# A six-layer windowed-attention and feed-forward kernel: layers in a hardware loop, the output added in a stage of its own, the softmax exponential first in ScalarE's step

## The chip, the cores and the metric

One core of one Trainium2 chip. The metric is device time in microseconds of one execution. Names of engines are those of the profile: PE is TensorE, PEld its weight loads, DVE VectorE, ACT ScalarE, POOL GpSimd, SP SyncE, which only issues transfers here.

## What is computed

The input is 16 sequences of 256 tokens with 128 features (4,096 tokens, float32). The reference, cut to what matters:

```
x = x + attn1(layernorm(x))                 # 16 heads of 8, windows of 64
y = layernorm(x)
for i in range(6):                          # DEPTH
    y = attn_layer(shift_tokens(y), ...) + y   # 16 heads of 64, window 32 and the one before it
    y = ffn_layer(shift_tokens(y), ...) + y    # 128 -> 2 x 341, gelu gate, -> 128
out = x + y
```

`attn_layer` normalizes q and k of each head, rotates them with tables, takes a softmax over 64 keys per query and projects back to 128 features. `ffn_layer` has a layer norm ahead of it. The last line matters here: the result of the six layers is added to x, the stream of the first attention.

## The kernel before, in words

**First stage.** 32 tiles of 128 tokens go through the first attention. `X1` keeps x as token rows. `xT` keeps the normalized stream turned, features on the partitions, and the six layers work on `xT` in place. At its end the four computing engines meet once (`meet(e, 1)`): each drains, counts one semaphore up, and waits for all four.

**The six layers.** Work goes in steps of one block of 128 tokens, 32 blocks a layer (`NBLOCKS`), two to a sequence. Every engine runs its own function once a step: `step_pe`, `step_act`, `step_dve`, `step_pool`, `step_sp`. A function holds the stages of several blocks at once, since the work is a software pipeline: in step t it takes q, k and v of block t (`pl.has(0)`), turns and scores block t-1 (`has(1)`), does the softmax of t-2, the weighted sum and output projection of t-3, and updates `xT` with block t-4. The feed-forward part of a sequence follows in steps 5 to 11 behind it, half of it in even steps (`b == 0`) and half in odd ones (`b == 1`); so two steps, a pair, are the unit that repeats: 96 pairs in all.

`steps` writes this out in Python: 12 steps (`DRAIN`), then for each of six turns 32 more. The last turn (`pl.last`) leaves out what lies past the last block. Between engines there are only semaphore waits. Their values come from `blocks`, `seqs` and `layers`, which add `pl.times(n)`, that is the turn times n, to a constant; with the turns written out each value is a plain number.

**Order on the engines.** Each engine takes its instructions in program order, and so an instruction that waits holds up all behind it. What the change touches, in the order of one step before:

- PE: q projection of t; transposes of the weights P of block t-3 into the pair of banks `PC` (they wait for `weighed` and `x_updated`); k projection; transposes of q of t-1 into `PC` (they wait for `scaled` and `pT_kept`); weighted sum of t-3 (128 small matmuls); v projection; transposes of k; feed-forward matmuls; scores of t-1 (`s_done`); output projection of t-3 (`y_done`).
- ACT: squares of q (L820); copy of the turned weights out of `PC` (`PT`, L823); exponential of t-2 (L827); squares of k (L832); copies of q, o, v, k; feed-forward activations.
- DVE: maximum of the scores (L990); in even steps the update of `xT` (L986); subtraction of the maximum (L997, `shifted`); in odd steps the update here; rotation of q (L960, L964, waits for the squares), sums of squares, rotation of k, mask into `PB`, sums, softmax denominator (L1023), feed-forward parts.

**The output.** In the last turn, two steps behind the last feed-forward update of a sequence (`seq(13)`), PE turns that sequence's 256 columns of `xT` back with two transposes (L748), DVE adds them to `X1` (L1039), and SP stores 128 KB for each sequence (L1217).

Of the kernel before, what the change touches and what calls it, by code (L numbers as in the profile page):

```python
# [8 lines left out]
ALU = mybir.AluOpType  # L9
# [23 lines left out]
HTILE = [(0, 128), (128, 128), (256, HID - 256)]  # L33
DRAIN = 12
NEG = 3.0e38
# [32 lines left out]
def build(nc, x_in, w_first, wqkv, wo, qkscale, fw1, fw2, vectors, c_rot, c_small, out):  # L68
    ctx = ExitStack()
    with ctx:  # L70
# [3 lines left out]
        def sem(name):  # L74
# [80 lines left out]
                                 "stored", "opened", "o_t", "o_sum", "zeroed",  # L155
# [7 lines left out]
        def give_ahead(e):  # L163
            e.sem_inc(S["phase"], PHASE_AHEAD)
            e.sem_inc(S["x_done"], SEQS)
# [444 lines left out]
        def steps(e, step):  # L610

            pl = Place(e, 0)
            for t in range(DRAIN):
                step(e, pl.at(t))
            for turn in range(DEPTH):
                pl = Place(e, turn, turn == DEPTH - 1)
                for t in range(DRAIN, DRAIN + NBLOCKS):
                    step(e, pl.at(t))

# [19 lines left out]
        def step_pe(e, pl):  # L639
# [4 lines left out]
            if pl.has(0):  # L644
# [12 lines left out]
                if pl.last and pl.seq(14) is not None:  # L657
                    e.wait_ge(S["o_sum"], pl.seq(14) + 1)
# [81 lines left out]
            q = pl.seq(13)  # L740
            if pl.last and q is not None:
                e.wait_ge(S["x_done"], seqs(pl, "x_done", SEQS + q, 1))
                if pl.has(0):
                    e.wait_ge(S["rotated"], blocks(pl, "rotated", 0, 2))
                elif q:
                    e.wait_ge(S["o_sum"], q)
                for h in range(BLOCKS):
                    last = tr(bank0[:, LEN + h * P:LEN + (h + 1) * P], xT[:, q * LEN + h * P:q * LEN + (h + 1) * P])  # L748
                last.then_inc(S["o_t"], 1)
# [62 lines left out]
        def step_act(e, pl):  # L812
            t, r, b, now = pl.t, pl.t % RING, pl.t % BLOCKS, pl.t % 2
            one, other = projections(t)
            bank0, bank1, bank2 = feed_banks(t)
            if pl.has(0):
# [7 lines left out]
            if pl.has(2):  # L824
                e.wait_ge(S["shifted"], blocks(pl, "shifted", 2, 1))
                rows = Sx[:, now, :, :, :].rearrange("p a w k -> p (a w k)")
                A_.activation(rows, rows, ACT.Exp).then_inc(S["exp_done"], 1)  # L827
# [125 lines left out]
        def step_dve(e, pl):  # L953
# [29 lines left out]
            def update_x():  # L983
                if pl.has(4):
                    e.wait_ge(S["y_done"], blocks(pl, "y_done", 4, 1))
                    V_.tensor_tensor(xT[:, pl.columns(4)], PC[:, 0:P], xT[:, pl.columns(4)], ALU.add).then_inc(S["x_updated"], 1)  # L986

# [3 lines left out]
            if b == 0:  # L991
                update_x()
            if pl.has(2):
# [5 lines left out]
            if b == 1:  # L999
                update_x()  # L1000
# [34 lines left out]
            q = pl.seq(13)  # L1035
            if pl.last and q is not None:
                e.wait_ge(S["o_t"], q + 1)
                new = X1[:, q * BLOCKS:(q + 1) * BLOCKS, :]
                V_.tensor_tensor(new, new, h3(bank0[:, LEN:2 * LEN], P), ALU.add).then_inc(S["o_sum"], 1)  # L1039
# [142 lines left out]

        def clear(dve):
# [11 lines left out]
        def _(sp):  # L1195
# [19 lines left out]
            for q in range(SEQS):  # L1215
                sp.wait_ge(S["o_sum"], q + 1)
                sp.dma_start(o[:, q * BLOCKS:(q + 1) * BLOCKS, :], X1[:, q * BLOCKS:(q + 1) * BLOCKS, :]).then_inc(S["stored"], 16)  # L1217
            sp.wait_ge(S["stored"], 16 * SEQS)

        @block.gpsimd  # L1220
        def _(pool):
# [10 lines left out]
            steps(pool, step_pool)  # L1232

        @block.scalar
        def _(act):
# [10 lines left out]
            steps(act, step_act)  # L1246

        @block.vector
        def _(dve):
            prepare(dve)  # L1250
            first_stage(dve, first_dve)
            meet(dve, 1)
            clear(dve)
            steps(dve, step_dve)

        @block.tensor
        def _(pe):
# [5 lines left out]
            steps(pe, step_pe)  # L1263

# [40 lines left out]
```

## Time and profile before

| what | value |
|---|---|
| time, median of 3 runs | 3303.15 us (3299.31 to 3314.26) |
| the profiled execution: its own time | 3314.26 us |
| its span, first to last instruction | 3312.4 us |
| instructions | 123078 |
| busy: PE, PEld, DVE, ACT, POOL | 95%, 83%, 85%, 77%, 79% |
| mean granted PE clock | 0.977 of full speed |

The profiled execution took 1.9 us more than its span and is the slowest of the three runs, 11.1 us above their median.

In the rows of a timeline the columns are start, duration, engine, line of the kernel, operation, tile written and tiles read with their shapes; "x3" is three instructions merged into one row, and a bracket at the end is the idle time of that engine before it and what ended it. Starts and durations are in us. Line 207 is the helper through which all matmuls go, line 210 the one for all transposes, so PE's work is told apart by tiles.

### The profile page before, as it was taken

The page shows a single profiled execution, that of the slowest core. Times are in us where ns is not written, and L with a number is a line of the kernel's source. Part 1 is how long each engine was busy: PE and PEld are TensorE (multiplying, and loading weights), DVE is VectorE, ACT ScalarE, POOL GpSimd, SP SyncE. Part 2 cuts the span into 40 slices and gives each one's busy share as a digit, 9 for nine tenths or more (in the row PEclk, how much of TensorE's full clock was granted, in tenths as well). Part 3 has the DMA queues.
Part 4 walks back from the last instruction along what each step waited for, and adds up shares of the span by engine and source line. Part 5 has one row for each costly group of instructions (what it writes and reads, how often), then busy time and mean ns, then how long its engine had stood idle before and what let it go on. Part 6 is the DMA issues. An engine that isn't in the chain of part 4 may idle for free.

```text
span 3312.4 us, 123078 instructions
## 1 busy us (share of the span) xinstructions
PE 3145.3 (95%) x52802; PEld 2738.7 (83%) x52802; DVE 2809.6 (85%) x3751; ACT 2550.6 (77%) x3699; POOL 2622.3 (79%) x2593
## 2 busy tenths in 40 slices
PE   7978999999999989999989999999999999999997
PEld 4647888888888878888878888888888888888886
DVE  7968888888888888888888888888888888888884
ACT  6756788777877878887878888878878777777875
POOL 6658888878878878888878888888888787878883
PEclk9989999999999999999999999999999999999997
DMA  2001111111211111121101111111111111111111
GB/s 65 2 10 37 60 38 37 34 34 41 64 37 34 41 32 42 37 63 35 41 28 47 37 58 40 34 34 43 40 58 40 33 35 39 38 34 34 41 34 37
DMA packets 57868, 129.81 MB, mean 39 GB/s; under 512 B 11120, under 2 KB 33264, under 8 KB 56560
## 3 DMA queue, kind: packets, MB, share of 16 engines
q1 hardware_dynamic: 57328, 121.94, 12.6%
q8 instruction: 421, 6.90, 0.9%
q14 instruction: 119, 0.97, 0.1%
HBM read 19.17 MB, written 2.10 MB: 6 GB/s over the span
## 4 chain that ended last, share of the span: by engine, by line
PE 90%; issue 4%; ACT 3%; POOL 2%; DVE 2%; DMA 0%; POOLq 0%; DVEq 0%; SPq 0%; ACTq 0%
PE pair L207 72%; PE pair L210 17%; POOL sq L395 0%; ACT qT L842 0%; ACT PT L823 0%; DVE wq_l L950 0%; DVE VB L317 0%; ACT sq L820 0%; ACT kT L859 0%; ACT oT L847 0%; POOL wq_l L950 0%; DVE qk L313 0%; ACT sq L832 0%; ACT VA L855 0%; ACT wq_h L920 0%
## 5 line engine op out<-in xcount | busy, mean ns | idle before, releaser
L1100 POOL TENSOR_TENSOR qk<-qk,ts 128x1024 f32<-128x1024 f32 x384 | 910.5, 2384 | 138.9 <-DVE ts L964 130.7
L1079 POOL TENSOR_TENSOR qk<-qk,rn 128x1024 f32<-128x1024 f32 x384 | 727.4, 1915 | 15.0
L960 DVE TENSOR_TENSOR qk<-pair,tab 128x1024 f32<-128x1024 f32 x384 | 468.5, 1220 | 271.4 <-ACT sq L820 265.8
L820 ACT ACTIVATE sq<-pair 128x1024 f32<-128x1024 f32 x192 | 197.0, 1026 | 455.4 <-PE pair L207 455.4
L207 PE MATMUL pair<-wq_h,xs_h 128*128 128x512 f32 x1154 | 516.4, 448 | 22.3 <-POOL xs_l L934 7.9
L1111 POOL TENSOR_TENSOR Sx<-Sx,rden 128x1024 f32<-128x1024 f32 x192 | 365.2, 1902 | 172.5 <-DVE rden L1026 172.5
L964 DVE TENSOR_TENSOR ts<-pair,tab 128x1024 f32<-128x1024 f32 x384 | 466.6, 1215 | 0.0
L207 PE MATMUL pair<-wq_h,xs_l 128*128 128x512 f32 x1152 | 465.1, 404 | 0.7 <-issue 0.6
L207 PE MATMUL pair<-wq_l,xs_h 128*128 128x512 f32 x1152 | 464.2, 403 | 0.3 <-issue 0.2
L968 DVE TENSOR_REDUCE ss<-sq 128x16 f32<-128x1024 f32 x384 | 464.2, 1209 | 0.0
L210 PEld LDWEIGHTS pair<-small,qk 128*128 128x128 f32 x3072 | 354.8, 144 | 84.2 <-issue 50.8
L210 PE MATMUL pair<-small,qk 128*128 128x128 f32 x3072 | 413.5, 279 | 6.6 <-POOL qk L1079 5.1
L207 PE MATMUL pair<-kT,qT 128*64 128x64 f32 x12288 | 400.4, 223 | 8.5 <-ACT kT L859 5.3
L207 PEld LDWEIGHTS pair<-kT,qT 128*64 128x64 f32 x12288 | 374.0, 138 | 41.1 <-issue 41.1
L207 PE MATMUL pair<-PT,VA 64*64 64x32 f32 x12288 | 379.8, 219 | 21.9 <-issue 21.9
L207 PE MATMUL pair<-PT,VB 64*64 64x32 f32 x12288 | 380.8, 221 | 17.3 <-issue 14.9
L842 ACT ACTIVATE qT<-pair 64x1024 f32<-64x1024 f32 x384 | 389.8, 1015 | 7.1 <-PE pair L210 4.7
L207 PE MATMUL pair<-oT,wo_sb 128*128 128x128 f32 x3072 | 393.7, 281 | 0.0
L207 PEld LDWEIGHTS pair<-PT,VB 64*64 64x64 f32 x12288 | 330.5, 135 | 53.7 <-issue 53.7
L207 PEld LDWEIGHTS pair<-oT,wo_sb 128*128 128x128 f32 x3072 | 357.4, 191 | 12.9
L207 PEld LDWEIGHTS pair<-PT,VA 64*64 64x64 f32 x12288 | 333.3, 135 | 20.2 <-issue 20.2
L981 DVE COPY pair<-small 128x1024 f32<-128x1024 f32 x192 | 235.8, 1228 | 66.3 <-ACT oT L847 62.4
(127 smaller groups left out, 6711.8 us busy)
## 6 DMA issues: line engine op xcount, KB each, us to landing
VB<-VA SPq DMA_DIRECT2D x192, 384.0 KB, 3.5
VB<-VA SPq DMA_DIRECT2D x96, 128.0 KB, 3.4
wq_raw<-wqkv SPq DMA_DIRECT2D x6, 1536.0 KB, 8.5
xf<-xT SPq DMA_DIRECT2D x96, 64.0 KB, 1.9
xf<-xT SPq DMA_DIRECT2D x96, 63.8 KB, 2.0
wo_sb<-wo SPq DMA_DIRECT2D x6, 512.0 KB, 3.7
X<-x_in SPq DMA_DIRECT2D x4, 512.0 KB, 7.1
out<-X SPq DMA_DIRECT2D x16, 128.0 KB, 2.0
```

What stands on the lines that cost most here:

```text
L207: return T_.matmul(out, lhsT, rhs, start=start, stop=stop, **k)
L210: return T_.transpose(out, in_, ident if idn is None else idn)
L820: A_.activation(sq[:, 0, :], one[:, :], ACT.Square).then_inc(S["squared"], 1)
L842: last = A_.activation(qT[rows, :, :, odd * WIN:(odd + 1) * WIN], PC[rows, :].rearrange("p (a w q) -> p a w q", a=PAIRS, w=4), ACT.Copy)
L960: V_.tensor_tensor(h3(qk[:, now, kind, :], DH), h3(source[:, :], DH), rep(tab[:, 2 * kind, b, :], HEADS, DH), ALU.mult)
L964: V_.tensor_tensor(ts[:, kind, :].rearrange("p (h a c) -> p h a c", **halves), swapped, sines, ALU.mult).then_inc(S["rotated"], 1)
L968: V_.tensor_reduce(ss[:, kind * HEADS:(kind + 1) * HEADS], h3(sq[:, kind, :], DH), axis=AX.X, op=ALU.add).then_inc(S["summed"], 1)
L981: V_.tensor_copy(h3(PB[:, :], P), rep(mask[:, bb * P:(bb + 1) * P], PAIRS, P)).then_inc(S["masked"], 1)
L1079: G_.tensor_tensor(x, x, bc(rn[:, then, kind * HEADS:(kind + 1) * HEADS], HEADS, DH), ALU.mult).then_inc(S["scaled"], 1)
L1100: G_.tensor_tensor(qk[:, now, kind, :], qk[:, now, kind, :], ts[:, kind, :], ALU.add).then_inc(S["added"], 1)
L1111: G_.tensor_tensor(x, x, bc(rden[:, now, :], HEADS, KEYS), ALU.mult).then_inc(S["weighed"], 1)
```

## The change

Three things change.

- `steps` runs the turns 0 to 4 in a hardware loop (`Fori`) of 32 steps on each engine; the 12 first steps and the last turn stay written out. In the loop the turn is a register, and so every semaphore value of `blocks`, `seqs`, `layers` and `shifted_rows`, and the address of each weight load from HBM, is worked out from a register.
- In a step, ACT's exponential moves from behind the copy of `PT` to the front, ahead of the squares of q. On DVE the update of `xT` comes behind the subtraction of the maximum in every step, where it stood ahead of it in even steps.
- The output part of the last turn goes. Behind the last step all four engines meet a second time, and then eight groups of 512 tokens go, in a hardware loop, through a copy on ACT out of `xT`, four transposes on PE into one bank, and one addition on DVE; SP stores 256 KB for each group.

```
         def steps(e, step):
...
-            for turn in range(DEPTH):
-                pl = Place(e, turn, turn == DEPTH - 1)
+            with e.Fori(0, DEPTH - 1) as i:
+                pl = Place(e, i)
                 for t in range(DRAIN, DRAIN + NBLOCKS):
                     step(e, pl.at(t))
+            pl = Place(e, DEPTH - 1, True)
+            for t in range(DRAIN, DRAIN + NBLOCKS):
+                step(e, pl.at(t))
...
         def step_pe(e, pl):
-                if pl.last and pl.seq(14) is not None:
-                    e.wait_ge(S["o_sum"], pl.seq(14) + 1)
...
-            q = pl.seq(13)
-            if pl.last and q is not None:
-                e.wait_ge(S["x_done"], seqs(pl, "x_done", SEQS + q, 1))
-                if pl.has(0):
-                    e.wait_ge(S["rotated"], blocks(pl, "rotated", 0, 2))
-                elif q:
-                    e.wait_ge(S["o_sum"], q)
-                for h in range(BLOCKS):
-                    last = tr(bank0[:, LEN + h * P:LEN + (h + 1) * P], xT[:, q * LEN + h * P:q * LEN + (h + 1) * P])
-                last.then_inc(S["o_t"], 1)
...
         def step_act(e, pl):
+            if pl.has(2):
+                e.wait_ge(S["shifted"], blocks(pl, "shifted", 2, 1))
+                rows = Sx[:, now, :, :, :].rearrange("p a w k -> p (a w k)")
+                A_.activation(rows, rows, ACT.Exp).then_inc(S["exp_done"], 1)
             if pl.has(0):
                 e.wait_ge(S["q_done"], blocks(pl, "q_done", 0, 1))
...
                 A_.activation(PT[:, :, :].rearrange("p a q -> p (a q)"), PC[:, :], ACT.Copy).then_inc(S["pT_kept"], 1)
-            if pl.has(2):
-                e.wait_ge(S["shifted"], blocks(pl, "shifted", 2, 1))
-                rows = Sx[:, now, :, :, :].rearrange("p a w k -> p (a w k)")
-                A_.activation(rows, rows, ACT.Exp).then_inc(S["exp_done"], 1)
...
         def step_dve(e, pl):
-            if b == 0:
-                update_x()
-            if pl.has(2):
                 e.wait_ge(S["maxed"], blocks(pl, "maxed", 2, 1))
...
-            if b == 1:
-                update_x()
+            if pl.has(4):
+                e.wait_ge(S["y_done"], blocks(pl, "y_done", 4, 1))
+                V_.tensor_tensor(xT[:, pl.columns(4)], PC[:, 0:P], xT[:, pl.columns(4)], ALU.add).then_inc(S["x_updated"], 1)
...
-            q = pl.seq(13)
-            if pl.last and q is not None:
-                e.wait_ge(S["o_t"], q + 1)
-                new = X1[:, q * BLOCKS:(q + 1) * BLOCKS, :]
-                V_.tensor_tensor(new, new, h3(bank0[:, LEN:2 * LEN], P), ALU.add).then_inc(S["o_sum"], 1)
...
+        FT1 = banks[0:2]
+        NT = GROUP // P
+        area = flat(qk[:, :, :, :]).rearrange("p (n c) -> p n c", c=GROUP)
+        o_in = area[:, 0, :]
+        def finish(e, who):
+            with e.Fori(0, GROUPS) as i:
+                if who == "act":
+                    e.wait_ge(S["o_t"], i + 1)
+                    A_.activation(o_in, xT[:, bass.ds(i * GROUP, GROUP)], ACT.Copy).then_inc(S["o_copied"], 1)
+                if who == "pe":
+                    e.wait_ge(S["o_copied"], i + 1)
+                    e.wait_ge(S["o_sum"], i + 1)
+                    for t in range(NT):
+                        last = tr(FT1[0][:, t * P:(t + 1) * P], o_in[:, t * P:(t + 1) * P])
+                    last.then_inc(S["o_t"], 1)
+                if who == "dve":
+                    e.wait_ge(S["o_t"], i + 2)
+                    V_.tensor_tensor(X1[:, bass.ds(i * NT, NT), :], X1[:, bass.ds(i * NT, NT), :],
+                                     h3(FT1[0][:, :], P), ALU.add).then_inc(S["o_sum"], 1)
...
-            for q in range(SEQS):
-                sp.wait_ge(S["o_sum"], q + 1)
-                sp.dma_start(o[:, q * BLOCKS:(q + 1) * BLOCKS, :], X1[:, q * BLOCKS:(q + 1) * BLOCKS, :]).then_inc(S["stored"], 16)
-            sp.wait_ge(S["stored"], 16 * SEQS)
+            for i in range(GROUPS):
+                sp.wait_ge(S["o_sum"], i + 2)
+                sp.dma_start(o[:, i * NT:(i + 1) * NT, :], X1[:, i * NT:(i + 1) * NT, :]).then_inc(S["stored"], 16)
+            sp.wait_ge(S["stored"], 16 * GROUPS)
...
             steps(pe, step_pe)
+            meet(pe, 2)
+            finish(pe, "pe")
```

`meet(e, 2)` stands behind `steps` on PE, ACT, DVE and POOL alike, `finish` on the first three. `o_t` and `o_sum` are counted up by one at the start, so that no wait in the new loop is against zero.

## Rows read from the trace of the kernel before

**Rows 1.** The page: busy time by engine, and the chain that ended last.

```profile
PE 3145.3 (95%) x52802; PEld 2738.7 (83%) x52802; DVE 2809.6 (85%) x3751; ACT 2550.6 (77%) x3699; POOL 2622.3 (79%) x2593
...
PE 90%; issue 4%; ACT 3%; POOL 2%; DVE 2%; DMA 0%; POOLq 0%; DVEq 0%; SPq 0%; ACTq 0%
```

**Rows 2.** Who waited for whom, whole span: total us, times, longest.

```profile
ACT sq L820 <- PE pair L207: 455.4, 191, 4.0
DVE qk L960 <- ACT sq L820: 265.8, 186, 6.6
...
DVE pair L981 <- ACT oT L847: 62.4, 114, 5.5
...
PE pair L207 <- issue: 41.2, 43, 1.5
...
POOL rnt L1119 <- POOL rnt L1116: 38.4, 197, 0.2
```

**Rows 3.** Timeline of an odd step.

```profile
985.86 1.23 DVE L990 TENSOR_REDUCE mx<-pair 128x16 f32<-128x1024 f32 x1
...
987.12 1.22 DVE L997 TENSOR_TENSOR Sx<-pair,mx 128x1024 f32<-128x1024 f32 x1
...
988.26 0.28 DVE L986 TENSOR_TENSOR xT<-pair,xT 128x128 f32<-128x128 f32 x1
...
989.24 1.02 ACT L820 ACTIVATE sq<-pair 128x1024 f32<-128x1024 f32 x1 [2.02 <-PE pair L207]
...
990.16 1.02 ACT L823 ACTIVATE PT<-pair 128x1024 f32<-128x1024 f32 x1
990.29 1.23 DVE L960 TENSOR_TENSOR qk<-pair,tab 128x1024 f32<-128x1024 f32 x1 [1.75 <-ACT sq L820]
...
991.06 1.06 ACT L827 ACTIVATE Sx<-Sx 128x1024 f32<-128x1024 f32 x1
...
991.32 1.07 PE L210 MATMUL pair<-small,qk 128*128 128x128 f32 x8
992.01 1.03 ACT L832 ACTIVATE sq<-pair 128x1024 f32<-128x1024 f32 x1
```

**Rows 4.** Timeline of the even step behind it.

```profile
1000.54 2.05 PE L207 MATMUL pair<-oT,wo_sb 128*128 128x128 f32 x16
...
1001.47 1.21 DVE L990 TENSOR_REDUCE mx<-pair 128x16 f32<-128x1024 f32 x1
...
1002.83 1.22 DVE L997 TENSOR_TENSOR Sx<-pair,mx 128x1024 f32<-128x1024 f32 x1
...
1003.83 1.03 PE L210 MATMUL pair<-small,Sx 128*128 128x128 f32 x8
1004.02 1.02 ACT L820 ACTIVATE sq<-pair 128x1024 f32<-128x1024 f32 x1 [2.79 <-PE pair L207]
...
1004.95 1.02 ACT L823 ACTIVATE PT<-pair 128x1024 f32<-128x1024 f32 x1
...
1006.11 1.06 PE L210 MATMUL pair<-small,qk 128*128 128x128 f32 x8
```

**Rows 5.** Timeline near the end: two waits that PE meets there.

```profile
3243.15 1.02 ACT L823 ACTIVATE PT<-pair 128x1024 f32<-128x1024 f32 x1 [3.70 <-PE pair L210]
...
3244.32 1.06 PE L210 MATMUL pair<-small,qk 128*128 128x128 f32 x8 [1.21 <-ACT PT L823]
```

**Rows 6.** The page: one of two instruction queues: packets, MB, share of time.

```profile
q8 instruction: 421, 6.90, 0.9%
```

**Rows 7.** Timeline of the last microseconds.

```profile
3308.13 0.48 DVE L1033 SCALAR_TENSOR_TENSOR xT<-pair,vec_b,xT 128x256 f32<-128x256 f32 x1 [3.02 <-PE pair L207]
...
3309.09 0.66 PE L210 MATMUL pair<-small,xT 128*128 128x128 f32 x2 [1.00 <-DVE X L1039]
3309.78 0.42 DVE L1039 TENSOR_TENSOR X<-X,pair 128x256 f32<-128x256 f32 x1 [0.84 <-PE pair L210]
```

**Rows 8.** Transfers over the whole span: KB each, us to landing.

```profile
out<-X SPq DMA_DIRECT2D x16, 128.0 KB, 2.0
```

More of the change, by code:

```diff
@@ L33 @@
 HTILE = [(0, 128), (128, 128), (256, HID - 256)]
+GROUP = 2 * LEN
 DRAIN = 12
+GROUPS = TOKENS // GROUP
 NEG = 3.0e38
@@ L154, in build @@
         S = {n: sem(n) for n in (*STEP, *PER_SEQ, *LOADS, *PARTS, *ONCE, *FIRST, "xf0", "xf1", "vb0", "vb1", "vb2", "vb3", "phase",
-                                 "stored", "opened", "o_t", "o_sum", "zeroed",
+                                 "stored", "opened", "o_copied", "o_t", "o_sum", "zeroed",
                                  "cleared", "waited")}
@@ L163, in give_ahead @@
         def give_ahead(e):
+            for n in ("o_t", "o_sum"):
+                e.sem_inc(S[n], 1)
             e.sem_inc(S["phase"], PHASE_AHEAD)
@@ L981, in write_mask @@
                 V_.tensor_copy(h3(PB[:, :], P), rep(mask[:, bb * P:(bb + 1) * P], PAIRS, P)).then_inc(S["masked"], 1)
[L983 to L986, printed above, removed]
             if pl.has(2):
@@ L1232, in _ @@
             steps(pool, step_pool)
+            meet(pool, 2)
         @block.scalar
@@ L1246, in _ @@
             steps(act, step_act)
+            meet(act, 2)
+            finish(act, "act")
         @block.vector
@@ L1254, in _ @@
             steps(dve, step_dve)
+            meet(dve, 2)
+            finish(dve, "dve")
         @block.tensor
```

## The prediction

> **What bounds the kernel now.** I read the page first. PE is busy 95% of the span and makes up 90% of the chain that ended last [rows 1]: what lengthens the time is what stops PE, or adds to it. The waits come next. ACT idles 2.4 us a step for the q projection and DVE 1.4 us a step for ACT's squares [rows 2]; these cost nothing as long as PE runs on. Then the timeline of one pair of steps tells how much air each handoff to PE has.
>
> In the odd step DVE starts the maximum at 985.86, subtracts at 987.12, updates `xT` at 988.26; ACT squares q at 989.24, copies `PT` at 990.16 until 991.18, and PE starts the q transposes at 991.32 [rows 3]. Those transposes write the banks that the copy reads. In the even step the output projection, which follows the scores, starts at 1000.54, but DVE gets to the maximum only at 1001.47, 0.9 us late: it is still at the layer norm of the step before [rows 4]. From there squares at 1004.02, `PT` at 1004.95 until 1005.97, q transposes at 1006.11. Near the end of the kernel, where PE does wait for this copy, it starts 0.15 us after the copy ends (3244.17 to 3244.32) [rows 5]; in both steps above it starts 0.14 us after. So the chain maximum, squares, `PT`, q transposes has no air in either step. What is put into it shows in the time.
>
> **Reordering on ACT and DVE.** The exponential (1.06 us, with 0.95 us from its start to the next start on ACT) now stands at the head of the chain and needs the subtraction.
> Odd step: the subtraction ends at 988.34, the exponential can start near 988.38 (a handoff of 0.04 us is my estimate, from the 0.03 us between the ends and starts of [rows 7]), the squares at 989.33 in place of 989.24. Loss 0.09 us.
> Even step: without the update ahead of it the subtraction starts 1.26 us after the maximum (as in [rows 3]), at 1002.73, and ends at 1003.95. Exponential 1003.99, squares 1004.94, `PT` 0.92 us later at 1005.86 until 1006.88, q transposes at 1007.03. Before: 1006.11. Loss 0.92 us.
> The update itself now starts 1.14 us after the subtraction, at 1003.87, ends at 1004.15, and the P transposes that wait for it start near 1004.22 in place of 1003.83. That 0.4 us lies inside the 0.92, not on top.
> Is the loss made up within a pair? Squares and q transposes are as far apart as before (2.09 us), so DVE stands to PE as it did, and from the odd step's rotation at 990.29 to the even step's maximum at 1001.47 DVE works almost without a break; it will be as late next time. ACT gains nearly 1 us behind the squares of q, which can only take the 0.09 back. So 0.92 us a pair, 96 pairs, 88 us. PE has halts that nothing in the trace explains, 43 of them, 41.2 us [rows 2]; one that falls between the odd squares and the even scores lets DVE catch up. With about half of 43 placed so, some 14 us come off (my choice): **74 us**. Bounds: 0, if all is absorbed, and 1.01 x 96 = 97 us.
>
> **The hardware loop.** Before, no value is worked out on the chip, so no row shows a register addition. I count the waits of the code: PE has 23 in an even step and 24 in an odd one. In the loop each needs its sum first. The nearest row for one more small instruction of a sequencer: POOL's L1119 starts 38.4/197 = 0.195 us after L1116 ends, with one wait and one plain count-up between them [rows 2]. So one costs between nothing and 0.195 us where it isn't covered; I take 0.065 us, a third, as the gap holds the handoff and two small instructions. An addition ahead of a wait that still blocks is free. What counts are those behind the wait that ends last: in the critical circle of a pair about five on ACT and DVE (`summed` ahead of the squares, `qkT_done` and `added` ahead of the rotation, one in the layer norm, `pT_done` ahead of the subtraction), and on PE about three in the even step, where one group of matmuls follows at once on another. 8 x 0.065 = 0.52 us a pair; the loop holds 80 pairs: **42 us**. Bounds: 0, and all 23 of PE's even step with the five at 0.13 us, 28 x 0.13 x 80 = 291 us. I stay near the lower end, since PE is handed 52802 matmuls and as many loads and is seldom found without work [rows 1].
> The page Advanced Engine Details and Errata of the Trainium skill (section Engine Queue Depths) gives TensorE a queue of 64 instructions; by that PE's three would be covered too and the term would be 26 us.
>
> Then the way back: five rounds, four jumps back, on every engine, in the middle of a layer where nothing covers them. PE's unexplained halts last 41.2/43 = 0.96 us [rows 2]; a transfer of 128 KB lands in 2.0 us [rows 8]. A jump costs PE at least 0, and I take three times the halt, 2.9 us, for code that has to be fetched anew and a pipeline that must find its pace: **12 us**. Upper bound 4 x 8 = 32 us, four transfers one behind the other.
> An instruction queue fetched 6.90 MB in 421 pieces, 16 KB each [rows 6]: code streams in pieces all along. The page Runtime: NRT & Kernel Launch (section Instruction fetch mechanics) says that this works ahead only in sequence, and that a taken branch out of the window stops for a fetch; if a loop were free of this, the sum would be 12 us smaller. This is the rule that speaks against the change; no run so far shows a branch.
>
> **The output.** Removed: PE's two transposes per sequence. Eight cost 1.03 to 1.07 us, so two cost 0.26 us of PE for some 12 sequences, 3 us; in the drain PE waits anyway. DVE's 16 additions lay in its idle time in part; I give nothing for them.
> Added, behind the last update of `xT`, which ends at 3308.61: now 3.8 us follow until the end of the span (3312.4) [rows 7]. Then: the meeting, estimate 0.5 us; the first copy on ACT. Its 512 columns have no row; half of the 1.06 us of a 1024-wide one and, as a fixed part, 0.1 is 0.63. Per group: four transposes at the pace of PE here, where two take 0.66 us [rows 7]: 1.1 to 1.3, I take 1.1; DVE's addition of 512 columns, between 0.42 (256) and 1.22 (1024) [rows 3, 7]: 0.69; two handoffs, 0.03 [rows 7] and 0.15 [rows 5]: 1.97 us. ACT's next copy hides beside DVE's addition. Eight groups 15.8 us. The last store, 256 KB against 128 KB in 2.0 us (end of the addition 3310.20 to 3312.4: 2.2): 2.6 us. Sum 0.5 + 0.7 + 15.8 + 2.6 = 19.6, less 3.8 and 3: **13 us**. Bounds 10 and 20 (register additions and the branch in each round).
>
> **Sum.** 74 + 42 + 12 + 13 = 141 us. Against the profiled execution (3314.26 us, span 3312.4) that is 3455 and 3453; the median of the runs is 3303.15, so the predicted time is **3444 us**, +4.3%.
>
> **Rivals.**
> *The reordering is absorbed.* DVE idles 1.4 us a step for ACT, and if the halts or the slower loop push PE back, the late maximum isn't late any more. For it: 0.9 us of lateness is all there is. Against: DVE's idle time lies ahead of the rotation, which moves along. Then 3303 + 67 = 3370 us.
> *PE's sequencer becomes the bound.* Additions in all of PE's even step uncovered: 74 + 291 + 12 + 13 = 390, or 3693 us; with half of them, about 3548. For it: the weighted sum and the scores are bursts of very short matmuls. Against: a queue must run empty before it counts.
> *Not slower.* ACT has the exponential behind it earlier and so copies `oT` earlier; DVE waited 62.4 us for that [rows 2]. If this shortened DVE's way from the odd rotation to the even maximum by 0.92 us, the loss would be gone, and if all 62.4 us came back, 3303 + 67 - 62 = 3308 us, no change. It decides from 0.9 us a pair on; in the odd step of the rows DVE has hardly 0.1 us of such idle time.
>
> **How the numbers follow.** Forecast (3400 to 3490) 0.66, absorbed 0.18, sequencer 0.12, not slower 0.04. The range takes the least of the first three, 10 + 40 + 0 = 50 us, half of the reordering's price and a free loop, and at the top the sequencer rival with half of its additions and some way on: 3350 to 3590. A measurement of this kernel tells about 0.5%, 16.5 us, from no change. Chances: faster 0.02, same 0.03, slower 0.95.
>
> **What the profile after would show.** PE waiting for ACT's `PT` copy about 0.8 us in nearly every even step, and nothing like it in odd ones; the q transposes 5.56 us after the maximum in even steps (4.64 before); DVE's update behind the subtraction; near 0.5 us a pair more in the looped turns than in the last one; a tail of 8 groups, 2 us each. Wrong it would be if looped turns and the last turn ran alike, if even steps kept 4.64 us, or if PE showed gaps inside its bursts.

## The result, and the profile after

| | before | after |
|---|---|---|
| median of the runs compared | 3305.47 us (3299.31 to 3314.26, 4 runs) | 3430.18 us (3414.51 to 3433.66, 4 runs) |
| profiled execution, its span | 3314.26 us, 3312.4 us | 3419.42 us, 3417.6 us |

The ratio is 1.0366, 95% interval 1.0326 to 1.0407: slower by 125 us, where the prediction had 141. The page of the kernel after, its parts that answer to [rows 1] and [rows 6], and its row of the output's stores that answers to [rows 8]:

```profile
span 3417.6 us, 126620 instructions
PE 3167.5 (93%) x52802; PEld 2724.6 (80%) x52802; DVE 2817.6 (82%) x3743; ACT 2579.9 (75%) x3707; POOL 2625.9 (77%) x2593
...
q8 instruction: 432, 7.08, 0.9%
...
PE 47%; DVE 21%; issue 15%; POOL 11%; ACT 5%; POOLq 0%; DVEq 0%; DMA 0%; ACTq 0%; SPq 0%
...
out<-X SPq DMA_DIRECT2D x8, 256.0 KB, 2.3
```

No engine has much more work: PE is busy 22 us more and ACT 29 us, in a span 105 us longer. What changed is the chain. PE made up 90% of it; now it is 47%, and DVE, POOL and "issue" (waiting for nothing that the profile shows) have taken the rest. The waits of the kernel after, in total us, times, longest, beside [rows 2]:

```profile
ACT Sx L814 <- DVE Sx L984: 412.4, 192, 9.9
DVE qk L955 <- ACT sq L819: 361.3, 192, 6.6
...
PE pair L211 <- issue: 63.1, 55, 3.2
PE pair L214 <- DVE xT L988: 61.2, 51, 9.1
...
PE pair L214 <- ACT PT L822: 4.5, 9, 1.4
```

ACT's idle time ahead of the squares (455.4 us before) now stands ahead of the exponential, 412.4 us, and DVE waits for the squares 361.3 us instead of 265.8. PE halts without a named cause 55 times instead of 43, and the longest such halt is 3.2 us instead of 1.5. And PE waits 61.2 us for DVE's update of `xT`. Five of these 51 waits, 9.14 us each and 45.7 us together, are the places where a layer begins and its weights are prepared (the first at 742.10 us, the last at 2831.64). The kernel before stands still at the same five places, for 5.07 to 7.68 us and 28.2 us together, but its view names no releaser there:

```profile
PE pair L210 <- issue: 30.0, 8, 7.7
```

New in the steps are the short ones, some 45 of about 0.3 us. The copy of `PT`, which the prediction named, holds PE by name only 9 times.

An even step of the kernel after, to be laid beside [rows 4] (start, duration, engine and line; in brackets the idle time ahead of it):

```profile
1060.73 2.05 PE L211 MATMUL pair<-oT,wo_sb 128*128 128x128 f32 x16
1061.57 1.21 DVE L980 TENSOR_REDUCE mx<-pair 128x16 f32<-128x1024 f32 x1
1062.82 1.22 DVE L984 TENSOR_TENSOR Sx<-pair,mx 128x1024 f32<-128x1024 f32 x1
1063.96 0.28 DVE L988 TENSOR_TENSOR xT<-pair,xT 128x128 f32<-128x128 f32 x1
1064.08 1.06 ACT L814 ACTIVATE Sx<-Sx 128x1024 f32<-128x1024 f32 x1 [2.64 <-DVE Sx L984]
1064.47 1.09 PE L214 MATMUL pair<-small,Sx 128*128 128x128 f32 x8 [0.29 <-DVE xT L988]
1065.04 1.01 ACT L819 ACTIVATE sq<-pair 128x1024 f32<-128x1024 f32 x1
1065.94 1.02 ACT L822 ACTIVATE PT<-pair 128x1024 f32<-128x1024 f32 x1
1067.11 1.06 PE L214 MATMUL pair<-small,qk 128*128 128x128 f32 x8
```

The eight transposes written from `Sx` are those of the weights P (the P transposes), the eight from `qk` those of q. From the maximum to the q transposes it is 1067.11 - 1061.57 = 5.54 us, where [rows 4] have 4.64. The start of the maximum and of the q transposes in the odd step ahead of it:

```profile
1045.97 1.23 DVE L980 TENSOR_REDUCE mx<-pair 128x16 f32<-128x1024 f32 x1
...
1051.52 1.06 PE L214 MATMUL pair<-small,qk 128*128 128x128 f32 x8
```

From one set of q transposes to the next, odd to even, it is 1067.11 - 1051.52 = 15.59 us; before it was 14.79 (991.32 to 1006.11, [rows 3, 4]). The other half of the pair, even to odd, went from 15.38 to 15.31 us. A pair of steps without a jump or a halt of PE, called clean below, takes 30.9 us in place of 30.2. Not every pair is like that: at each of the four jumps back of the loop the instructions wait for nothing the profile shows, on every engine. One of these places:

```profile
933.70 0.35 SPq L1120 DMA_DIRECT2D wq_raw<-wqkv  x1
934.08 1.23 DVE L980 TENSOR_REDUCE mx<-pair 128x16 f32<-128x1024 f32 x1 [3.85 <-issue]
934.25 0.49 PE L211 MATMUL pair<-wq_h,xs_h 128*128 128x512 f32 x1 [2.90 <-issue]
934.70 1.91 POOL L1062 TENSOR_TENSOR qk<-qk,rn 128x1024 f32<-128x1024 f32 x1 [2.92 <-issue]
```

The end of the kernel after, beside [rows 7]: the last update of `xT`, then the groups of the new output stage.

```profile
3397.02 0.48 DVE L1021 SCALAR_TENSOR_TENSOR xT<-pair,vec_b,xT 128x256 f32<-128x256 f32 x1 [1.66 <-PE pair L211]
3397.92 0.63 ACT L1176 ACTIVATE qk<-xT 128x512 f32 x1 [1.77 <-DVEq L177]
...
3404.34 1.09 PE L214 MATMUL pair<-small,qk 128*128 128x128 f32 x4 [0.99 <-DVE X L1185]
3405.55 0.63 ACT L1176 ACTIVATE qk<-xT 128x512 f32 x1 [1.45 <-PE pair L214]
3405.58 0.69 DVE L1185 TENSOR_TENSOR X<-X,pair 128x512 f32 x1 [1.39 <-PE pair L214]
3406.42 1.09 PE L214 MATMUL pair<-small,qk 128*128 128x128 f32 x4 [0.99 <-DVE X L1185]
```

A group takes 3406.42 - 3404.34 = 2.08 us; from the end of the last update to the end of the span it is 3417.6 - 3397.50 = 20.1 us, 16.3 more than the 3.8 before.

### The profile page after: what moved, and what is told of

The parts are those of the page before. It is cut to its first block, busy times and chain, and to the rows that moved or that the text cites. A ratio compares the mean times of both kernels' runs of the same rounds, so it can differ in the third digit from the quotient of the medians.

```text
span 3417.6 us, 126620 instructions
## 1 busy us (share of the span) xinstructions
PE 3167.5 (93%) x52802; PEld 2724.6 (80%) x52802; DVE 2817.6 (82%) x3743; ACT 2579.9 (75%) x3707; POOL 2625.9 (77%) x2593
## 4 chain that ended last, share of the span: by engine, by line
PE 47%; DVE 21%; issue 15%; POOL 11%; ACT 5%; POOLq 0%; DVEq 0%; DMA 0%; ACTq 0%; SPq 0%
PE pair L211 38%; PE pair L214 9%; POOL qk L1062 5%; DVE ss L963 5%; DVE ts L959 5%; DVE pair L976 2%; DVE den L1011 2%; DVE qk L955 2%; ACT sq L819 2%; POOL Sx L1094 1%; POOL qk L1083 1%; DVE mx L980 1%; DVE Sx L984 1%; POOL rnt L1099 1%; POOL rn L1108 1%
## 5 line engine op out<-in xcount | busy, mean ns | idle before, releaser
L955 DVE TENSOR_TENSOR qk<-pair,tab 128x1024 f32<-128x1024 f32 x384 | 468.3, 1220 | 364.0 <-ACT sq L819 361.3
L211 PE MATMUL pair<-wq_h,xs_h 128*128 128x512 f32 x1154 | 515.2, 447 | 34.9 <-issue 16.4
L814 ACT ACTIVATE Sx<-Sx 128x1024 f32<-128x1024 f32 x192 | 203.4, 1060 | 412.4 <-DVE Sx L984 412.4
L214 PE MATMUL pair<-small,qk 128*128 128x128 f32 x3104 | 418.7, 279 | 31.1 <-POOL qk L1062 11.0
L214 PE MATMUL pair<-small,Sx 128*128 128x128 f32 x1792 | 243.5, 280 | 67.0 <-DVE xT L988 61.2
```

The costliest lines, as they stand in the source:

```text
L211: return T_.matmul(out, lhsT, rhs, start=start, stop=stop, **k)
L214: return T_.transpose(out, in_, ident if idn is None else idn)
L955: V_.tensor_tensor(h3(qk[:, now, kind, :], DH), h3(source[:, :], DH), rep(tab[:, 2 * kind, b, :], HEADS, DH), ALU.mult)
```

## The experiments

All were timed in five rounds against the kernel before on the same chip. The times are medians, the ratios stand with their 95% intervals.

### The three parts, each alone

**e1: the order alone.** The exponential first and the update last, in code that is written out, with the old output.

```
+            if pl.has(2):
+                e.wait_ge(S["shifted"], blocks(pl, "shifted", 2, 1))
+                rows = Sx[:, now, :, :, :].rearrange("p a w k -> p (a w k)")
+                A_.activation(rows, rows, ACT.Exp).then_inc(S["exp_done"], 1)
             if pl.has(0):
                 e.wait_ge(S["q_done"], blocks(pl, "q_done", 0, 1))
...
-            if b == 0:
-                update_x()
...
-            if b == 1:
-                update_x()
+            update_x()
```

> Order alone (exponential first on ACT, update of xT behind the subtraction on DVE), turns written out and output as before. My theory, as predicted: the even step's chain maximum, subtraction, exponential, squares, PT, q transposes grows by 0.9 us, and the pair by 0.7 to 0.9: 65 to 85 us, 3370 to 3390. Rival, the loop and not the order makes the pairs longer: clean pairs stay at 30.2 us and the time within 15 us of before, below 3320.

Measured: 3364.38 us, 1.0173 (1.0159 to 1.0186), +57 us. A clean pair takes 30.9 us, as in the kernel after, and the q transposes of even steps start 5.54 us after the maximum. The whole of the new even step is there without a loop.

**e2: the loop alone.**

```
-            for turn in range(DEPTH):
-                pl = Place(e, turn, turn == DEPTH - 1)
+            with e.Fori(0, DEPTH - 1) as i:
+                pl = Place(e, i)
                 for t in range(DRAIN, DRAIN + NBLOCKS):
                     step(e, pl.at(t))
+            pl = Place(e, DEPTH - 1, True)
+            for t in range(DRAIN, DRAIN + NBLOCKS):
+                step(e, pl.at(t))
```

> Loop alone, order and output as before. My prediction's terms: 42 us for register additions and 12 for four jumps, 3360, with clean pairs 0.5 us longer in looped turns. What the trace of the changed kernel suggests instead: clean pairs keep 30.2 us (additions cost nothing), four jumps of about 4 us, 16 us in all, near 3322. A third: the written-out last turn of the changed kernel was only 4 us longer than before and each looped one 18, so the loop could cost 10 us a turn beyond the order: 3355.

Measured: 3370.7 us, 1.0181 (1.0161 to 1.0200), +60 us, more than any of the three readings expected. But a clean pair takes 30.32 us, only 0.15 more than the 30.17 written out. In an odd step the squares start 3.44 us after the maximum, against 3.38 in [rows 3] (985.86 to 989.24):

```profile
1354.80 1.22 DVE L993 TENSOR_REDUCE mx<-pair 128x16 f32<-128x1024 f32 x1
...
1358.24 1.02 ACT L823 ACTIVATE sq<-pair 128x1024 f32<-128x1024 f32 x1 [2.10 <-PE pair L207]
```

So one handoff of the chain grew by about 0.07 us (2.56 to 2.63 in even steps), and 0.15 x 80 = 12 us are in the clean pairs. The trace has the additions themselves, under the name ALU_OP: 890 on PE, 990 on DVE, 1000 on ACT and 1145 on POOL, 32 to 40 ns each. That is 11 a pair on PE, where the prediction counted one for each of 47 waits. The rest of the 60 us is in single places. One kind is the five starts of a layer, where PE stands still for 39.4 us in place of 28.2 (7.89 us each). The four layers that contain a jump take 517.8, 518.8, 520.0 and 519.7 us, where the kernel before has 505.5, 501.3, 498.0 and 511.3. The first layer, which has no jump back, takes 501.5 in place of 491.9. A jump of this kernel:

```profile
1438.99 1.23 DVE L993 TENSOR_REDUCE mx<-pair 128x16 f32<-128x1024 f32 x1 [2.98 <-issue]
1439.16 0.35 SPq L1140 DMA_DIRECT2D wq_raw<-wqkv  x1
1440.07 0.79 PE L207 MATMUL pair<-wq_h,xs_h 128*128 128x512 f32 x1 [3.03 <-issue]
1445.90 1.90 POOL L1082 TENSOR_TENSOR qk<-qk,rn 128x1024 f32<-128x1024 f32 x1 [8.34 <-issue]
```

PE and DVE halt 3 us, which is what the prediction took for a jump. POOL halts 8.34 us, and `qk`, which it should scale, is what PE waits for next (12.1 us at the four jumps). SP issues the weight loads for the next layer while POOL halts: POOL's last work ended at 1437.56. POOL's halt is two halts. These rows are its branch, the first instruction behind it and the second one, both work on registers (the semaphore that the second waits for had been counted up by POOL itself at 1437.56):

```profile
L615 POOLq COMPARE_BRANCH  x1: 45/45/45, 1437.3 to 1437.3; - x1
L615 POOLq FUSED_REGOPS  x1: 50/50/50, 1440.2 to 1440.2; - x1
L1081 POOLq FUSED_REGOPS  x1: 43/43/43, 1445.8 to 1445.8; - x1
```

Behind the branch POOL is back after 2.9 us, as PE and DVE are, and then it stands still for another 5.6 us. At the other three jumps of e2 the two are 2.6 to 2.9 and 4.8 to 5.7 us.

**e3: the output stage alone.** Its code is that of the diff; the additions in the steps (`o_t`, `o_sum` for sequence 13) are gone, and `finish` and `meet(..., 2)` stand behind them.

```
+            meet(pe, 2)
+            finish(pe, "pe")
```

> Output stage alone, turns written out and order as before. Predicted term 13 us: 3318; by the tail of the changed kernel 16.3 us longer behind the last update, less 3 us of transposes saved: the same 13. Rival, the drain in front of it runs at the higher clock when the output transposes are gone (in the changed kernel it was 7.7 us shorter): only 5 to 6 us, 3311.

Measured: 3315.98 us, 1.0028 (1.0012 to 1.0044), +9 us (4 to 15). The three parts add up to 57 + 60 + 9 = 126 us, as ratios 3.82% against 3.66% for the whole change. The intervals leave room for some 16 us by which they might help or hinder each other.

### Inside the order

**e4: the exponential first, the update where it was.** The first half of the diff of e1.

```
+            if pl.has(2):
+                e.wait_ge(S["shifted"], blocks(pl, "shifted", 2, 1))
+                rows = Sx[:, now, :, :, :].rearrange("p a w k -> p (a w k)")
+                A_.activation(rows, rows, ACT.Exp).then_inc(S["exp_done"], 1)
```

> Only the exponential first on ACT; DVE's update stays ahead of the subtraction in even steps. If the exponential in the chain is the whole loss, as I predicted, it is as large as with both (q transposes 5.6 us after the maximum in even steps against 4.65), 3370 to 3395. Rival: PE's wait for the late update is the loss; then this run costs less than 20 us, below 3325, and the P transposes stay 2.36 us behind the maximum.

Measured: 3393.28 us, 1.0266 (1.0250 to 1.0281), +88 us: alone it costs more than with the late update. A clean pair takes 31.1 us, and the q transposes start 5.74 us after the maximum. The wait that the prediction named is there, in this kernel:

```profile
PE pair L210 <- ACT PT L827: 79.0, 91, 2.1
```

**e5: the update late, the exponential where it was.** The second half.

```
-            if b == 0:
-                update_x()
...
-            if b == 1:
-                update_x()
+            update_x()
```

> Only DVE's update behind the subtraction in even steps; the exponential stays behind PT. By the rows of before the P transposes wait until 2.9 us after the maximum in place of 2.36, the q transposes until 5.2 in place of 4.65: if what counts is the lateness at PE, 0.5 us a pair, 45 to 50 us, near 3353. Rival: the update's place is harmless alone, since in the run with the exponential alone moving it saved 29 us: within 10 us of before.

Measured: 3339.07 us, 1.0108 (1.0084 to 1.0132), +36 us, less than the 45 to 50 expected. A clean pair takes 30.6 us. In even steps the P transposes start 2.77 us after the maximum and the q transposes 5.08 us, 0.44 later than before (4.64). The two halves are not a sum: 88 + 36 = 124, together 57. With the exponential first, DVE's update ahead of the subtraction is in the way of the whole chain; moving it behind lets the subtraction start 1.25 us after the maximum in place of 1.47, and the q transposes come at 5.54 in place of 5.74.

**e12: the exponential first in odd steps only.** There the update was already behind the subtraction.

```
+            if pl.has(2) and b == 1:
+                e.wait_ge(S["shifted"], blocks(pl, "shifted", 2, 1))
...
-            if pl.has(2):
+            if pl.has(2) and b == 0:
```

> Before, with the exponential first in odd steps only, where it costs the chain 0.07 to 0.09 us and clears ACT for the copies behind. If DVE's lateness at the even maximum (0.9 us) is all the air that matters, no change: within 8 us of before. If the earlier oT copy shortens DVE's way, halts of PE are absorbed better and up to 10 us come off. If the 0.09 us of the odd step counts against PE, 9 us are added.

Measured: 3311.87 us, 1.0035 (1.0012 to 1.0058), +12 us (4 to 19). In the odd step the exponential starts right behind the subtraction, and the q transposes start 5.55 us after the maximum in place of 5.46 (991.32 - 985.86, [rows 3]): the 0.09 us of the prediction's odd step. The next even step keeps the delay (4.75 us in place of 4.64): there the update stands ahead of the subtraction and waits for PE's output projection, and the subtraction starts 1.46 us after the maximum in place of 1.37. A tenth of a microsecond in each of 96 pairs is 10 us. So even where the update was already behind the subtraction, the exponential is no better placed at the head.

### Inside the loop

**e6: values from a register, without a jump.** A loop of one round holds the first five layers.

```
+            with e.Fori(0, 1) as i:
+                for turn in range(DEPTH - 1):
+                    pl = Place(e, i + turn)
+                    for t in range(DRAIN, DRAIN + NBLOCKS):
+                        step(e, pl.at(t))
```

> Turns 0 to 4 written out, but inside a hardware loop of a single round, so that every semaphore value still comes from a register and no jump back over the turn is made. If additions carry the loop's cost (my prediction: 42 of 54 us), most of the 60 us stays: 3350. If the jumps and what they break carry it, 8 us stays (0.1 us a clean pair, as in the loop-only run) and the time is 3312 to 3322.

Measured: 3300.42 us, 0.9997 (0.9979 to 1.0015). This looks like free additions, but it tests nothing. The first lines of the three pages, of e6, of e2 and of e8 (below):

```profile
span 3292.8 us, 123093 instructions
```

```profile
span 3368.6 us, 126540 instructions
```

```profile
span 3331.7 us, 125829 instructions
```

e6 has 15 instructions more than the 123078 of the kernels without a loop, e2 has 3462 more, and on PE e6 has a single addition against 890: a loop of one round was turned into plain numbers. What the additions cost is therefore read from the clean pairs of e2 and e8, which are 30.32 us in both (in e8 only where it is looped; its written-out layers have 30.17).

**e7: jumps that don't go far.** A loop of two rounds over one count-up stands ahead of each of the layers 1 to 4, on every engine.

```
+                if 0 < turn < DEPTH - 1:
+                    with e.Fori(0, 2) as i:
+                        apart(e)
```

> Before, with a two-round hardware loop around one semaphore count-up on every engine ahead of turns 1 to 4: as many jumps back, but over a few instructions and with no register in any wait of the steps. If a jump as such costs 3 us or more on each engine, 12 to 30 us, 3320 to 3335. If only the far target costs (code fetched anew), less than 1 us a jump: no change, 3300 to 3312.

Measured: 3304.22 us, 0.9992 (0.9975 to 1.0008): four loops with a short jump back on each engine cost nothing. It is not the jump as an instruction that costs.

**e8: one far jump.** Two rounds over two layers each, the last two layers written out.

```
+            with e.Fori(0, 2) as i:
+                for k in range(2):
+                    pl = Place(e, 2 * i + k)
+                    for t in range(DRAIN, DRAIN + NBLOCKS):
+                        step(e, pl.at(t))
```

> Hardware loop over two written-out turns, two rounds, then turns 4 and 5 written out with plain numbers: one jump back in place of four, 128 of 160 steps with register values. If jumps carry the cost: about a quarter of the 60 us, 15 us, plus 6 for the additions, 3325. If additions carry it: four fifths, 48 us, 3355.

Measured: 3333.79 us, 1.0079 (1.0051 to 1.0108), +26 us. The layers take 506.8, 517.1, 508.3 and 506.3 us, where those of the written-out kernels average 504: the one with the jump stands out by 10. The two pairs of steps at the jump take 34.9 and 36.9 us; over the same two pairs of the written-out kernels they are 9.6 us too long. Two looped layers in which no jump falls are 3 and 4 us over 504, which is hardly more than the spread (the layer written out behind them has 506.3). Taken as they are, one jump and four looped layers make 10 + 4 x 4 = 26.

**e10: e2 with the bulk loads four steps later.** SP's loads of the next layer's weights (1.9 MB) are issued at `DRAIN + 4` in place of `DRAIN`, which is the first step behind the jump.

```
-            if not pl.last and t == DRAIN:
+            if not pl.last and t == DRAIN + 4:
```

> The loop alone, and SP issues the 1.9 MB of weight loads of the next turn four steps later, away from the jump. In the loop-only run POOL stood still 7.2 to 8.4 us behind a jump, PE and DVE 3 us, and the weight load is issued in the same microseconds. Theory: the code of POOL stands in line behind the weights; then POOL's halt falls to about 3 us, a jump costs 4 in place of 10 us, and the time falls by 20 to 28 us from 3371 to near 3346. Rival: POOL's halt is its own cost of a jump; then it stays at 8 us and the time within 6 us of 3371.

Measured: 3344.75 us, 1.0141 (1.0113 to 1.0168); e2 had 1.0181 (1.0161 to 1.0200). A jump of this kernel, beside that of e2:

```profile
1427.52 1.23 DVE L993 TENSOR_REDUCE mx<-pair 128x16 f32<-128x1024 f32 x1 [3.12 <-issue]
1428.68 0.79 PE L207 MATMUL pair<-wq_h,xs_h 128*128 128x512 f32 x1 [3.25 <-issue]
1430.74 1.91 POOL L1082 TENSOR_TENSOR qk<-qk,rn 128x1024 f32<-128x1024 f32 x1 [4.80 <-issue]
```

PE and DVE halt as long as before. POOL halts 4.8 to 5.1 us at the jumps, in e2 7.2 to 8.4; the expectation had 3. The two pairs at a jump are 4.5 us longer than two clean ones on average, in e2 8.7, which over four jumps makes 16 us; the ratios differ by 0.0040 x 3305 = 13 us, where 20 to 28 were expected. The first of POOL's two halts is as long as in e2, the second is shorter:

```profile
L615 POOLq FUSED_REGOPS  x1: 50/50/50, 1428.3 to 1428.3; - x1
L1081 POOLq FUSED_REGOPS  x1: 43/43/43, 1430.6 to 1430.6; - x1
```

It is 2.3 us in place of 5.6.

**e11: the same late loads in the written-out kernel**, with the edit of e10.

```
-            if not pl.last and t == DRAIN:
+            if not pl.last and t == DRAIN + 4:
```

> Before, written out, with only the weight loads four steps later, as a control for the run beside it. No change if loads cost nothing where there is no jump: within 6 us of before. If loads also hold up code that streams in sequence, the halts move with them and the sum stays the same.

Measured: 3305.68 us, 1.0008 (0.9990 to 1.0026). Without a jump the place of the loads doesn't matter, so e10 gained over e2 at the jumps.

### A shorter output stage

**e9: the output directly from `xT`.** It leaves out ACT's copy, takes two PSUM banks by turns, and is written out.

```
+            for i in range(GROUPS):
+                if who == "pe":
+                    if i >= 2:
+                        e.wait_ge(S["o_sum"], i)
+                    for t in range(NT):
+                        at = i * GROUP + t * P
+                        last = tr(FT1[i % 2][:, t * P:(t + 1) * P], xT[:, at:at + P])
+                    last.then_inc(S["o_t"], 1)
```

> The output in a stage of its own, but written out, transposed straight out of xT without ACT's copy, and into two banks in turn, so that PE's four transposes (1.1 us) run beside DVE's addition (0.69 us). Against the output-only run (2.08 us a group) a group costs 1.1 us: 8 us less, so no longer than before: 3299 to 3308. If the handoffs between engines and not PE's work fill the 2.08 us, no more than 3 us is won.

Measured: 3303.93 us, 1.0019 (1.0000 to 1.0038). PE transposes without a pause and DVE's additions follow each other by 1.04 us, half of the 2.08 of the kernel after:

```profile
3289.20 4.46 PE L214 MATMUL pair<-small,xT 128*128 128x128 f32 x20 [0.71 <-DVEq L177]
...
3291.17 0.69 DVE L1187 TENSOR_TENSOR X<-X,pair 128x512 f32<-128x512 f32 x1 [0.17 <-PE pair L214]
...
3292.21 0.69 DVE L1187 TENSOR_TENSOR X<-X,pair 128x512 f32<-128x512 f32 x1 [0.35 <-PE pair L214]
```

Eight groups then are 8.3 us shorter, and from the last update of `xT` to the end of the span it is 11.2 us in e9 and 20.4 in e3. In the ratios this doesn't show: those of e3 and e9 differ by 0.0009, 3 us, within their intervals. In the two traced executions the stretch ahead of it, from the last maximum to the last update, took 52.4 us in e9 at a granted clock of .84 and 46.9 in e3 at .96. It still isn't faster than the kernel before, which has most of this work inside the steps. None of the twelve kernels is faster by more than its interval.

## Why it came out so, step by step

The direction and the range (3350 to 3590) held, and the likeliest case was the one that came: 3430 us against 3444. The sum was 14 us from the measured time by luck: errors in its terms had different signs.

| term | predicted | measured | from |
|---|---|---|---|
| order | 74 | 57 | e1 |
| register additions | 42 | 12 in the clean pairs of e2, 3 at most in those of the kernel after | e2, e8, e1 |
| four jumps back | 12 | 35 in e2, 15 in the kernel after (two pairs at each jump against two clean ones) | their traces |
| looped code at other places | not in the sum | 11 in e2 at the five starts of a layer, and a few more | e2 |
| output | 13 | 9 | e3 |

**The order.** That the chain from the maximum to the q transposes had no air was right: its length in even steps was forecast as 5.56 us and is 5.54. Missed was what a pair makes of it. The odd-to-even distance grew by 0.80 and the other shrank by 0.07, so 0.7 us a pair stayed of the 0.92. The step that failed is that ACT's gain "can only take the 0.09 back". It took that: DVE's maximum, which lay 0.93 us behind the start of the output projection, now lies 0.84 behind it (1060.73 to 1061.57), and from the odd maximum to the even one it is 15.60 us, before 15.61. But from the even q transposes to the next odd maximum it is 9.74 us in place of 9.91, another 0.17 back. The kernels with the exponential first in even steps show this (e1 and e4, 9.74), and those with it behind `PT` there don't (e5 9.89, e12 9.91). ACT's copy of `oT` starts 3.17 us behind these transposes in place of 4.00; this is the mechanism of the rival "not slower" at a fifth of the size that it needed. That it runs through this copy wasn't tested by itself. 0.7 x 96 = 67 us; the 57 of e1 leave some 10 us for the pairs in which a halt of PE hid it, near the 14 that had been chosen; that the halts take it off isn't shown. The rival "absorbed" (3370) is out, since e1 alone costs 57.

**The wait that carries it.** The prediction named PE's wait for the `PT` copy, 0.8 us in nearly every even step. It is named 9 times. PE stands still twice instead. The P transposes, which wait for DVE's update, start 2.90 us behind the maximum in place of 2.36, and from them to the q transposes it is 2.64 us in place of 2.28 (1064.47 to 1067.11, 1003.83 to 1006.11), a standstill of 0.36 us that the view doesn't name. I had given the handoff from the end of the update 0.07 us (4.15 to 4.22); it is 1064.47 - 1064.24 = 0.23, and 0.10 in e1, where the value is a plain number. In the trace one addition of PE stands between the update and the transposes (1064.38), so the 0.13 us are the loop's. That the update's lateness "lies inside the 0.92, not on top" was right: the even chain grows by 1.10 us with the exponential alone (e4), by 0.44 with the late update alone (e5) and by 0.90 with both (e1). The cost of two edits on parallel branches isn't their sum.

**The additions.** The step that failed is the count, "each needs its sum first". The trace of e2 has 11 additions a pair on PE and not 47, and 12 to 14 on DVE, ACT and POOL. At the two handoffs that can be read one costs 0.07 us (ACT's squares) and 0.13 (PE's P transposes), so 0.065 us was not too much; 0.52 us a pair was, against 0.15 in e2. In the kernel after it is less still. Its looped clean pairs take 30.87 to 30.91 us, those of e1 30.86 and those of its own last turn 30.87. That is the sign which the prediction gave for being wrong, that looped turns and the last turn run alike, and for this term it came. Why the 0.15 us of e2 is not there I can't say; PE's own addition lies in the time that it stands before the q transposes. The rival in which PE's sequencer becomes the bound (3548 or more) rested on the same count and fell with it. By the page Advanced Engine Details and Errata of the Trainium skill (section Engine Queue Depths), which gives TensorE a queue of 64 instructions, that term would have been 26. The 12 of e2 are nearer to this than to 42; that the queue is the reason isn't shown, as there were fewer additions to hide.

**The jumps back.** PE's halt was well guessed, 2.9 us forecast and 2.90 and 3.03 in the rows. The error was to price the jump by PE's halt alone. Every engine halts, one behind the other in the same chain: DVE 3 to 4 us, and POOL up to 8.9 (e8). The two pairs at a jump are 8.7 us longer than two clean ones in e2, 4.5 in e10 and 3.7 in the kernel after. The first of them takes 33.9 to 34.8 us there in place of 30.9. POOL makes the difference, and within POOL its second halt. Behind the branch it is back after 2.6 to 3.2 us in all three kernels. The next instruction follows after 4.8 to 5.7 us in e2, after 2.2 to 2.5 in e10, and after 0.1 in the kernel after:

```profile
L619 POOLq FUSED_REGOPS  x1: 50/50/50, 934.5 to 934.5; - x1
L1061 POOLq FUSED_REGOPS  x1: 43/43/43, 934.6 to 934.6; - x1
```

There SP issues its loads at the same place (933.70), so the loads by themselves don't cost; they lengthen a second halt where there is one. That this halt waits for another piece of POOL's code is my reading. The transfers support it: in e2 the second instruction queue moves pieces of 8 KB near 1439.5 and then none before 1444.0 and 1444.5, while the packets of the loads run from 1440 to 1446, and POOL goes on at 1445.8. In e10, without the loads, it moves them near 1428.0 and 1428.75, and POOL goes on at 1430.6. For which engine a piece is, the trace doesn't tell, nor why the kernel after needs no second one. The far jump costs and the short one of e7 doesn't, so it is not the branch as such; that it is the code which has to come is the reading that fits. By the page Runtime: NRT & Kernel Launch of the Trainium skill (section Instruction fetch mechanics) a taken branch forces a fetch when its target lies outside of the pages that the engine holds; e7 and e8 agree with that.

In the kernel after the four layers with a jump take 522.5, 520.7, 520.5 and 525.5 us, 18 more than before: about 10 for the order, 3 or 4 for the jump, the rest for looped code. That is less for the loop than in e2, by 8.7 - 3.7 = 5 us at each jump and by the 0.15 us of the clean pairs. Yet the medians of the parts add up to that of the whole. The traced execution of the kernel after is 11 us below the median of its runs, and what the slower ones lose isn't traced, so this stays open.

**The output.** Predicted 2.0 us a group, measured 2.08; the tail grew by 16.3 us where 15.8 was the forecast. By the 9 us of e3 some 7 us came back rather than 3, but its interval, 4 to 15, holds the 13 of the prediction too.

**The runs of the kernel after differ.** With the profiled one they are five, and they split into 3414.5 and 3419.4 us, at a mean granted clock of .978, and 3429.5 to 3433.7 at .972. The profile is of the faster pair, so its span is 105 us longer than that of the kernel before, while the medians differ by 125. Part of this lies in the drain, the stretch behind the last maximum: from there to the last update of `xT` it took 55.7 us before (3252.89 to 3308.61) and 48.0 after (3349.51 to 3397.50), although this work is the same or less. The drain of the kernel before took 47.1 us in e6 and 49.4 in e7, whose drain is the same code.

## What to carry to other kernels

Look for the chain without air, and price an edit by the length it adds to that chain, once for two edits that delay parallel branches of the same step; an engine that idles 2 us a step still sets the end if its output stands in that chain. Price a loop's way back by the slowest engine to resume, not by the busiest, and keep bulk loads away from the first step behind it; the arithmetic for the waits is the small part, and the trace lets one count it. Look for places that come once a layer: a wait of 5 to 9 us there is hidden in a sum over the whole span. A loop of one round tells nothing of a loop, so count instructions before believing such an experiment.

## What the runs showed of the hardware that I had not expected

POOL was idle for 8.34 us at a far jump of e2, 4.80 us with the 1.9 MB of loads four steps away, and 2.92 us in the kernel after, with the loads at the jump. The first halt was 2.6 to 3.2 us each time, and a second one right behind it made the difference. PE halted 2.3 to 3.3 us and DVE 2.7 to 3.9 in all of them.

The granted clock in the drain. The windows of both kernels, first the kernel after (stretch; length; busy us of PE, PEld, DVE, ACT, POOL with counts; granted clock as a share of 2.4 GHz; share of DMA; GB/s), then the kernel before:

```profile
3355.00:3375.00 20.00, 14.80 (x317) 13.27 (x310) 5.49 (x19) 12.30 (x25) 6.39 (x17) 1.00 0.04 9
3375.00:3397.50 22.50, 14.72 (x76) 11.88 (x76) 5.79 (x12) 14.90 (x23) 2.88 (x8) 0.85 0.00 0
```

```profile
3255.00:3275.00 20.00, 16.17 (x344) 14.75 (x344) 6.41 (x19) 11.87 (x20) 5.16 (x12) 1.00 0.05 11
3275.00:3308.60 33.60, 23.99 (x84) 19.39 (x84) 8.11 (x22) 17.30 (x30) 5.19 (x15) 0.55 0.21 57
```

Before the drain PE was busy 14.80 and 16.17 of 20 us, at the full level in both. In the drain the clock granted was .85 in one and .55, close to the lower level of 1.2 GHz, in the other; PE did 76 matmuls in 22.5 us there and 84 in 33.6 here. So the 8 us that the drain was shorter in the kernel after go with the clock of this execution, not with its code: the same drain as before ran at .96 in e6 (47.1 us) and at .90 in e7 (49.4 us).

What the 43 to 55 halts of PE of about 1 us in the midst of its bursts are, in written-out code too, stays open; no run aimed at them.
